# One straight run of 46 expert pairs, and a Silu on ScalarE, in a transformer block with a mixture of experts

## What was changed

ScalarE writes `Silu` of the first product straight into the second product's operand `uu`; its tanh, VectorE's product and the semaphore between them are gone, for the pairs and for the shared units. As the operand is now silu and not twice silu, 4.0 becomes 2.0 in the gates and 0.25 becomes 0.5 for the shared sum. The pairs of both groups are one straight run of 46 on all engines, without loops, and without emptying the pipeline between the groups. Two of VectorE's additions in the first stage come one pair later, and on VectorE a pair's weights come ahead of the additions. The core of it:

```diff
-UNROLL = 4
-LOOPS = (5, 2)
+WEIGHTS = 4
-ADD_AT = ([7, 8, 12, 13], [9, 10, 15, 16, 21, 22])
+ADD_AT = ([8, 9, 12, 13], [9, 10, 15, 16, 21, 22])
...
-                def pair_tanh(r, i, k):
-                    q0 = r * PAIRS + k
-                    act.wait_ge(o.h, shared + UNROLL * i + q0 + 1)
-                    nc.scalar.activation(th[q0 % 2], ps_h[q0 % 2], ACT.Tanh, scale=0.5).then_inc(o.t, 1)
+                def pair_silu(q):
+                    act.wait_ge(o.h, shared + q + 1)
+                    act.wait_ge(o.used, RING + shared + q - 1)
+                    nc.scalar.activation(uu[q % 2], ps_h[q % 2], ACT.Silu).then_inc(o.u, 1)
...
-                for r in range(GROUPS):
-                    bring(r, 0, 0)
-                    bring(r, 0, 1)
-                    pair_tanh(r, 0, 0)
-                    bring(r, 0, 2)
-                    with act.Fori(0, LOOPS[r]) as i:
-                        for k in range(UNROLL):
-                            pair_tanh(r, i, k + 1)
-                            out_rows(r, i, k)
-                            bring(r, i, k + 3)
-                            store(r, i, k)
...
+                bring(0)
+                bring(1)
+                pair_silu(0)
+                bring(2)
+                for q in range(ROUTED):
+                    if q + 1 < ROUTED:
+                        pair_silu(q + 1)
+                    out_rows(q)
+                    if q + 3 < ROUTED:
+                        bring(q + 3)
+                    store(q)
...
-                def activations(n, slot):
-
-                    dve.wait_ge(o.t, n + 1)
-                    nc.vector.scalar_tensor_tensor(uu[slot], th[slot], 1.0, ps_h[slot],
-                                                   ALU.add, ALU.mult).then_inc(o.u, 1)
...
-                    with dve.Fori(0, LOOPS[r]) as i:
-                        for k in range(UNROLL):
-                            pair_activations(r, i, k)
-                            pair_weights(r, i, k + UNROLL - 1)
...
+                for q in range(WEIGHTS - 1):
+                    pair_weights(q)
+                for q in range(ROUTED):
+                    if q + WEIGHTS - 1 < ROUTED:
+                        pair_weights(q + WEIGHTS - 1)
+                    k = q - PAIRS
+                    if k in ADD_AT[f]:
+                        add_part(f, 0, ADD_AT[f].index(k))
...
+                for q in range(ROUTED):
+                    if q + 2 < ROUTED:
+                        pair_transposes(q + 2)
+                    if q + 1 < ROUTED:
+                        pair_hidden(q + 1)
+                    else:
+                        hidden(late, xT[shared // NH])
+                        hidden(late + 1, xT[shared // NH])
+                    pair_products(q)
```

More of the change, by code:

```diff
@@ L310, in build @@
         work = sb("work", [P, 2 * RING, CHUNK])
-        th = [work[:, i, :] for i in range(RING)]
         uu = [work[:, RING + i, :] for i in range(RING)]
@@ L393, in build @@
         more_rows = more_xT.rearrange("p (t d) -> p t d", d=D)
-        w12c = [region_c[:, i, :].rearrange("p (a f) -> p a f", a=2) for i in range(UNROLL)]
+        w12c = [region_c[:, i, :].rearrange("p (a f) -> p a f", a=2) for i in range(WEIGHTS)]
         qp_f = sb("qp", [P, PARTS * SEQ // 2])
@@ L480, in build @@
             o.h = sem(f"f{f}_hidden")
-            o.t = sem(f"f{f}_tanh")
             o.u = sem(f"f{f}_act_ready")
@@ L639, in pairs, with load @@
                 o = ffn[f]
-                def load(r, i, k):
-                    q0 = r * PAIRS + k
-                    if k >= 2 or r:
-                        sp.wait_ge(o.pt, UNROLL * i + q0 - 1)
-                    rows = sorted_x[r].rearrange("(j t p) d -> j p t d", p=P, t=2)
-                    sp.dma_start(xld[q0 % 2][:, :, :], rows[bass.ds(UNROLL * i + k, 1)].rearrange(
-                        "j p t d -> (j p) t d")).then_inc(o.xl[q0 % 2], 16)
-                for r in range(GROUPS):
[L652 to L656, removed]
-                        for k in range(UNROLL):
-                            load(r, i, k + 2)
-                    for k in range(UNROLL * LOOPS[r] + 2, PAIRS):
-                        load(r, 0, k)
+                def load(q):
+                    r, k = q // PAIRS, q % PAIRS
+                    if k == 0:
+                        for s, count in moved(MOVES * SCATTERS[GROUPS * f + r], MOVES):
+                            sp.wait_ge(s, count)
+                    if q >= 2:
+                        sp.wait_ge(o.pt, q - 1)
+                    rows = sorted_x[r].rearrange("(j t p) d -> j p t d", p=P, t=2)
+                    sp.dma_start(xld[q % 2][:, :, :], rows[k]).then_inc(o.xl[q % 2], 16)
+                for q in range(ROUTED):
+                    load(q)
             constant_rows()
@@ L936, in run_ffn, with silu @@
                 late, late_units = shared + ROUTED, NH * CHUNKS - shared
-                def tanh(n):
+                def silu(n):
                     act.wait_ge(o.h, n + 1)
-                    nc.scalar.activation(th[n % RING], ps_h[n % RING], ACT.Tanh, scale=0.5).then_inc(o.t, 1)
+                    act.wait_ge(o.used, n + 1)
+                    nc.scalar.activation(uu[n % RING], ps_h[n % RING], ACT.Silu).then_inc(o.u, 1)
                 if f:
                     for n in range(4):
-                        tanh(n)
+                        silu(n)
                         if n == 1:
@@ L951, in run_ffn @@
                         for n in range(2):
-                            tanh(4 + 2 * (c - LAST_CHUNKS[0]) + n)
+                            silu(4 + 2 * (c - LAST_CHUNKS[0]) + n)
                     if f == 0 and c == GC + 1:
@@ L960, in run_ffn @@
                     exps(f, 1)
[L962 to L968, removed]
-                                         ACT.Copy).then_inc(o.pe, 1)
-                def pair_tanh(r, i, k):
-                    q0 = r * PAIRS + k
-                    act.wait_ge(o.h, shared + UNROLL * i + q0 + 1)
-                    nc.scalar.activation(th[q0 % 2], ps_h[q0 % 2], ACT.Tanh, scale=0.5).then_inc(o.t, 1)
@@ L976, in out_rows @@
[L976 to L990, removed]
@@ L992, in run_ffn, with bring @@
-                for r in range(GROUPS):
-                    bring(r, 0, 0)
-                    bring(r, 0, 1)
-                    pair_tanh(r, 0, 0)
-                    bring(r, 0, 2)
-                    with act.Fori(0, LOOPS[r]) as i:
-                        for k in range(UNROLL):
-                            pair_tanh(r, i, k + 1)
-                            out_rows(r, i, k)
-                            bring(r, i, k + 3)
-                            store(r, i, k)
[L1003 to L1011, removed]
+                def bring(q):
+                    act.wait_ge(o.pt, q + 1)
+                    act.wait_ge(o.h, shared + q - 1)
+                    nc.scalar.activation(xTp[q % 2][:, :], ps_tp[q % 2][:, 0:2 * P],
+                                         ACT.Copy).then_inc(o.pe, 1)
@@ new lines, in pair_silu, with out_rows @@
+                def pair_silu(q):
+                    act.wait_ge(o.h, shared + q + 1)
+                    act.wait_ge(o.used, RING + shared + q - 1)
+                    nc.scalar.activation(uu[q % 2], ps_h[q % 2], ACT.Silu).then_inc(o.u, 1)
+                def out_rows(q):
+                    act.wait_ge(o.used, RING + shared + q + 1)
+                    act.wait_ge(o.ys[q % 2], 16 * (q // 2 + 1))
+                    nc.scalar.activation(ysb[q % 2].rearrange("p t d -> p (t d)"),
+                                         ps_y[q % 2][:, 0:2 * D], ACT.Copy).then_inc(o.ye, 1)
@@ new lines, in store @@
+                def store(q):
+                    act.wait_ge(o.ye, 2 + q + 1)
+                    rows = sorted_y[q // PAIRS].rearrange("(j t p) d -> j p t d", p=P, t=2)
+                    act.dma_start(rows[q % PAIRS], ysb[q % 2][:, :, :]).then_inc(o.ys[q % 2], 16)
+                bring(0)
[9 more added lines that the diff above has]
+                    store(q)
+                    if prologue and q - PAIRS in PROLOGUE_PAIRS:
+                        i = PROLOGUE_PAIRS.index(q - PAIRS)
+                        use(None, 0, i, START[i][3])
@@ L1013, in run_ffn @@
                 for m in range(late_units):
-                    tanh(late + m)
+                    silu(late + m)
                     if prologue and m < PROLOGUE_LATE:
@@ L1274, in place @@
                         dve.drain()
-                        nc.vector.tensor_scalar(esum[:, :], esum[:, :], 1.0, 4.0, ALU.add, ALU.mult)
+                        nc.vector.tensor_scalar(esum[:, :], esum[:, :], 1.0, 2.0, ALU.add, ALU.mult)
                         dve.drain()
@@ L1302, in add_shared @@
                     summed = ps_o if f == 0 and n > late else ps_y[0]
-                    nc.vector.scalar_tensor_tensor(rows, summed.rearrange("p (t d) -> p t d", t=CT), 0.25,
```

(111 more changed lines are left out.)

## The computation

```python
def ffn(x):                       # x: 4096 x 128
    gates = softmax(x @ router_w)             # 14 routed experts
    masked = top 2 of gates, divided by their sum + 1e-9
    _ffn = lambda h, W1, W2: silu(h @ W1) @ W2    # 128 -> 256 -> 128, h is x rms-normed, times rms_w
    return sum over routed e of masked[:, e] * _ffn_e(x) + sum of 2 shared _ffn(x)

x = x + 0.5 * ffn(layernorm(x))
x = x + attention(layernorm(x))   # 16 heads of 8, causal, with a position bias
x = x + 0.5 * ffn(layernorm(x))
```

## The kernel as it stood

| what | before |
|---|---|
| time, median of 3 | 1096.56 us |
| profiled execution, its own time | 1093.5 us |
| profiled execution, span of the trace | 1091.8 us |
| mean granted TensorE clock | 0.938 |
| TensorE busy, share of the span | 933.3 us, 85% |
| VectorE busy | 754.5 us, 69% |
| ScalarE busy | 498.9 us, 46% |
| GpSimd busy | 398.8 us, 37% |

### One profiled run, no edit

The page is one execution under the profiler, slowest core; times in us unless marked ns, Lnnn a source line. Parts: engine busy times, 40 slices in busy tenths (PEclk is TensorE's granted clock), DMA queues, the critical chain, the costliest instruction groups (busy, mean ns, idle before and its releaser), DMA issues.

```text
span 1091.8 us, 20505 instructions
## 1 busy us (share of the span) xinstructions
PE 933.3 (85%) x6961; PEld 578.0 (53%) x6961; DVE 754.5 (69%) x1816; ACT 498.9 (46%) x817; POOL 398.8 (37%) x479
## 2 busy tenths in 40 slices
PE   3686779889779999999999999999998856799885
PEld 3455778765333444444444444444443335688753
DVE  5765445856887778887788877888776256467655
ACT  1121435442034666566655656656655512355521
POOL 6665623453572220102201022035302554605564
PEclk9689889989878999999999999999999986999998
DMA  9612434436202042400423004230000012345522
GB/s 300 191 44 64 124 98 134 130 103 167 68 19 49 1 123 47 87 6 1 123 47 83 9 1 123 47 76 17 2 2 17 32 41 76 120 121 153 140 75 61
DMA packets 84252, 85.25 MB, mean 78 GB/s; under 512 B 11732, under 2 KB 73444, under 8 KB 81700
## 3 DMA queue, kind: packets, MB, share of 16 engines
q1 hardware_dynamic: 50842, 55.08, 18.9%
q0 software_dynamic: 8192, 16.79, 5.3%
q10 hardware_dynamic: 25132, 12.26, 3.8%
HBM read 52.48 MB, written 37.45 MB: 82 GB/s over the span
## 4 chain that ended last, share of the span: by engine, by line
PE 53%; DVE 15%; DMA 13%; issue 8%; DVEq 3%; ACT 3%; another core or an unknown queue 2%; POOLq 1%; POOL 1%; ACTq 0%; SPq 0%
PE banks L1897 10%; PE banks L1867 10%; PE banks L1880 10%; DMA region_a<-sorted_y,pos 4%; DVE nmax L1446 4%; PE banks L1796 4%; DMA region_c<-sorted_y,pos 3%; PE banks L1783 3%; PE banks L1714 3%; DMA region_b<-sorted_y,pos 2%; PE banks L1870 2%; PE banks L1883 2%; PE banks L1697 2%; DVE nmax_late_keys L1446 2%
## 5 line engine op out<-in xcount | busy, mean ns | idle before, releaser
L1078 ACT ACTIVATE work<-banks 128x1024 f32<-128x1024 f32 (+3 forms) x384 | 300.8, 812 | 225.6 <-PE banks L1883 166.6
L1446 DVE TENSOR_REDUCE nmax<-banks 128x1 f32<-128x512 f32 (+3 forms) x432 | 271.8, 665 | 52.4 <-PE banks L1870 24.9
L1867 PE MATMUL banks<-ks,qs 75*128 75x512 bf16 (+3 forms) x576 | 177.4, 339 | 11.4 <-DVE nmax L1446 5.3
L1294 DVE SCALAR_TENSOR_TENSOR work<-work,banks 128x512 f32<-128x512 f32 x156 | 106.3, 685 | 102.1 <-ACT work L974 50.1
L1897 PE MATMUL banks<-work,vaug 128*9 128x512 f32 (+3 forms) x1536 | 162.8, 496 | 2.1 <-ACT work L1078 2.1
L1880 PE MATMUL banks<-qs,ks 78*128 78x512 bf16 (+3 forms) x576 | 156.2, 333 | 8.1 <-ACT work L1078 3.2
L807 POOL DMA_INDIRECT sorted_x<-region_b,pos x112 | 111.0, 991 | 127.4 <-DVEq L1252 63.5
L1446 DVE TENSOR_REDUCE nmax_late_keys<-banks 128x1 f32<-128x384 f32 (+3 forms) x176 | 109.3, 638 | 43.3 <-PE banks L1870 38.4
L1796 PE MATMUL banks<-region_c,work 128*128 128x128 f32 x736 | 106.1, 290 | 33.5 <-DVE work L1294 27.1
L1867 PEld LDWEIGHTS banks<-ks,qs 75*128 75x128 bf16 x576 | 55.7, 99 | 129.2 <-DVE nmax L1446 60.8
L1796 PEld LDWEIGHTS banks<-region_c,work 128*128 128x128 f32 x736 | 94.4, 200 | 40.9 <-DVE work L1294 20.3
(11 more groups left out here) (188 smaller groups left out, 1185.4 us busy)
## 6 DMA issues: line engine op xcount, KB each, us to landing
xld<-sorted_x SPq DMA_DIRECT2D x92, 128.0 KB
sorted_y<-ysb ACTq DMA_DIRECT2D x92, 128.0 KB
qs<-q_scr SPq DMA_DIRECT2D x36, 192.0 KB
ks<-k_scr SPq DMA_DIRECT2D x36, 192.0 KB
q_scr<-qp SPq DMA_DIRECT2D x15, 256.0 KB
region_c<-q_scr SPq DMA_DIRECT2D x12, 192.0 KB
region_c<-k_scr SPq DMA_DIRECT2D x12, 192.0 KB
k_scr<-kp SPq DMA_DIRECT2D x9, 256.0 KB
```

The source lines that it names most:

```text
L1078: nc.scalar.activation(pT[s % 2][pair][:, :, 0:w], ps_s[pair][:, :, 0:w], ACT.Exp).then_inc(s_e, 1)
L1294: nc.vector.scalar_tensor_tensor(uu[slot], th[slot], 1.0, ps_h[slot], ALU.add, ALU.mult).then_inc(o.u, 1)
L1446: nc.vector.tensor_reduce(dst, ps_in_turn[SLOT["bank", u * NB + n]][:, 0:len(pieces) * w].rearrange("p (h j) -> p h j", j=w), axis=AXX, op ...
L1867: last = mm(dst, qs[g][0:PASS1_ROWS, h, it * P:(it + 1) * P], ks[g][0:PASS1_ROWS, h, j0:j0 + w], start=True, stop=not diagonal)
```

## Timing with the edit

Faster: a run takes 2.3% less time than it did.

| what | before | after |
|---|---|---|
| time, median | 1094.79 us (10 runs of that job) | 1066.22 us (10 runs) |
| ratio | | 0.9771, 95% interval 0.9721 to 0.9820 |
| profiled execution, its own time | 1093.5 us | 1072.53 us |
| profiled execution, span | 1091.8 us | 1070.8 us |
| mean granted TensorE clock | 0.938 | 0.931 |

What follows compares the result with a forecast made beforehand. It took the end to hang on how early the second expert stage's group 0 ends, gathers following. Some 18 us there and 16 us in the first stage, plus 3 us for ScalarE: 1097 - 34 + 3, near 1064 us, range 1040 to 1086.

Steps and rivals of the forecast that it cites:

- largest term: Expert stages: group 0's 23 pairs go from about 3.0 to 2.4 us each through a shorter chain, 14 us a stage.
- Silu in the shared units: Before the pairs: VectorE loses 0.69 us in each of 16 and 8 shared units, perhaps a third on the path, 3 us a stage.
- What bounds the kernel: Second expert stage: gathers run from group 0's last store almost to the end, so how early group 0 ends counts; no size.
- VectorE's additions: VectorE's order in the expert stages: additions that wait for gathers no longer stand before an activation; no size of its own.
- boundary term: Between the two groups of pairs: without loops the pipeline is no longer emptied there, 1 to 2 us.
- The table loads: ScalarE: it must change between Exp and Silu some six times, allowed 3 us as a cost.
- The way to the other side: Pairs: straight code read only once pauses in every pair, 0.5 us more in each of 92, 1120 us; slower given 0.08.

## Review

### Why the prediction was right in its sum and wrong in its largest term

The kernel became 25 us faster (ratio 0.9771), by a second job 28 us (0.9744); 33 us were forecast (1064 from 1097) and the median came at 1066.22. The direction and the size of the whole were right; the terms add up to 1066 rather than to the 1064 that was written (1097 - 34 + 3). The largest term was not right. That the sum came out all the same is luck: what the pairs did not give came from places that the prediction priced too low or at nothing.

**The main cause, priced too low: Silu in the shared units.** The shared experts' work, which stands before and after the pairs, got 3 us a stage in the prediction, and the pairs of sorted tiles (46 a stage, 23 in each of group 0 and group 1) 15 to 16. With Silu in the shared units alone, while the pairs kept tanh, VectorE's product and their loops, the kernel took 0.9822 of the time before (0.9772 to 0.9872), 20 us less. With Silu in the pairs too, loops kept, it took 0.9875 (0.9805 to 0.9944): nothing more that can be measured. Silu in the pairs alone was not run. Attention's key products began at 243.2 us with Silu in the shared units alone, against 255.9 and 252.7 in two traces of the kernel before. All six traces with Silu in the shared units have that landmark at 235.3 to 243.2, all five with tanh at 250.9 to 256.6. The chain of waits of the kernel before shows how two pieces of it arise (start, length, what). First, ahead of the pairs, where VectorE works out group 1's places and scales the experts' weights in its own order:

```profile
81.92 0.39 DVE esum L1270
...
83.32 0.69 DVE work L1294
84.01 0.27 DVEq L1124
84.28 0.26 DVE w L1123
...
84.68 0.69 DVE work L1294
85.37 0.27 DVEq L1124
85.63 0.26 DVE w L1123
...
86.04 0.69 DVE work L1294
```

The shared unit's product (L1294) stands between other work on VectorE, and TensorE needs it for the unit's second product. With Silu on ScalarE it does not wait for VectorE there, and the pairs start 4.7 us earlier (94.1 against 98.8; 3 us was forecast, so this term was nearly right in the first stage). Second, behind the pairs, which the prediction did not count:

```profile
238.21 1.23 DVE kp L1517
239.62 0.70 DVE work L1294
...
240.46 2.04 PE banks L1714 x8
242.50 1.72 PE banks L1930 x8
244.30 1.20 ACTq L1027
```

A late shared unit's product waits behind 4 us of splitting keys on VectorE (235.4 to 239.4), TensorE waits for it, then ScalarE, and ScalarE is the one that stores the keys. In the change the chain has no such item and the key store starts at 228.27. From group 0's last copy to attention's first product it is 80.0 us instead of 84.0. With Silu in the shared units alone these two pieces are 4.3 and 3.6 us of the 12.7 up to attention. The other 4.8 us are group 0's pairs, which that run leaves as they were; its 68.3 us there are those of the repeated trace of the kernel before (68.2), so this part is the scatter of single traces. In the second stage the shared units ahead of the pairs gave under 1 us instead of 3: from the end of attention's products to the pairs 40.9 us against 41.5, and the traces of the two kinds overlap.

**The step that failed: the 23 pairs of group 0 from 3.0 to 2.4 us each, 14 us a stage.** They went from 73.1 to 66.6 us in the first stage and from 69.4 to 64.6 us in the second, and when both kernels were profiled again only from 68.2 to 65.2 and from 69.3 to 67.5. In sum that is 5 to 11 us instead of 28. The prediction took it that a shorter chain between the two products would absorb late engines. But the slowness beside the scatters is not one of that chain: with Silu everywhere and the loops kept, group 0 of the second stage still took 68.9 us, and 11 to 14 pairs were done when the last scatter had been issued in all but one of the traces, whatever the kernel. Without group 1's scatters in that stage the same 23 pairs took 54.1 us in the kernel before and 54.3 in the changed one. So there the scatters cost 15 and 10 us, and the tanh, the VectorE product and the loops nothing beside that. The exception is a first stage of the changed code in which 20 pairs were done at the last of 32 scatters. The changed kernel's timeline in a pause beside the scatters (columns: start, length, instruction, idle time before and its releaser):

```profile
103.44 1.16 PE L1732 MATMUL banks<-xTp,region_c 128*128 128x128 f32 x8 [1.78 <-ACT xTp L959]
...
108.41 0.60 ACT L965 ACTIVATE work<-banks 128x512 f32<-128x512 f32 x1 [5.02 <-remote]
109.16 2.05 PE L1744 MATMUL banks<-region_c,work 128*128 128x128 f32 x8 [4.55 <-issue]
...
110.06 0.76 DVE L1330 COPY region_c<-w 128x512 f32 x2 [6.40 <-remote]
```

The product is done at 104.6; ScalarE starts its Silu only at 108.41, after 5.02 us in which it waits for nothing that the trace knows, and VectorE stands for 6.40 us at the same time. What the scatters do to these engines (transfers, descriptors or the reading of instructions) was not separated. In a like pause of the kernel before, in which ScalarE stood 5.03 us up to 146.80, the DMA view has no packet on the instruction queues from 140 to 148.5 us, which speaks against the reading of instructions there.

**What bounds the kernel: right in the two traces compared, but one of three limits.** The prediction said that the end hangs on when group 0 of the second stage has stored its last rows, since gathers follow one another from there to the end. The span ended 115.5 us after group 0's last output copy before and 115.3 us after it in the change. In the other traces it is 110.7 to 129.6 us, and two other limits show. When the kernel before was profiled again, the chain over its last 50 us was TensorE's late shared units (118.6 us). And with Silu in the shared units alone group 0's last copy came at 957.5, 2 us behind the change, yet the span ended 10.9 us later, because GpSimd stood 14.04 us until group 1's last pair was stored:

```profile
1005.81 2.79 DMA region_a<-sorted_y,pos
...
1009.06 0.35 DVE xs L1157
...
1010.44 0.70 DVE work L1297
...
1011.27 1.13 PE banks L1798 x8
...
1023.28 1.82 DMA sorted_y<-ysb
...
1025.85 0.94 POOL region_c L824
```

The chain passes from a gather to VectorE's additions of gathered rows (L1157), from them to a pair's product behind them (L1297), and from the product to TensorE. The prediction named this place (VectorE's additions, which wait for gathers, would no longer stand before an activation) and gave it no price. From group 0's last output copy to group 1's it took 65.4 us there. In the change it took 49.1, although VectorE stood up to 7.3 us for one gather. Over all traces it is 52.1 to 65.4 us with tanh in the pairs and 48.7 to 54.2 with Silu; how much of that is the additions was not separated.

**The straight run: the boundary term is about right, the rest stays open.** The prediction gave 1 to 2 us a stage to the joining of the groups and nothing to the turns of the loops. The three traces with joined groups have 64.6, 66.3 and 67.5 us for group 0 in the second stage, the six others that kept the scatters 68.7 to 69.7. Yet with Silu the joined run (0.9744) and two separate straight groups (0.9746) measured alike. Writing the loops out in the kernel before, with nothing joined, took 0.9762 of the time (0.9707 to 0.9818), with the groups joined and tanh kept 0.9884 (0.9846 to 0.9922). So Silu (0.9822 in the shared units alone, 0.9875 everywhere with loops) and the straight code each bring half of the whole or more when alone, and they do not add. The traces locate the first gain. They do not locate the second: the profiled execution with written-out loops was the slowest of its four runs (1087.36 us against 1072.87 to 1080.31). Its one stretch that is clearly shorter is attention, 643.9 us from its first product to the second stage's pairs against 651.1 and 650.9 in the kernel before, and the edit leaves attention alone. Why straight code alone is worth 2.4%, and why joining cost with tanh, stays open.

**The table loads: counted as 3 us, seven more of 1.283 us appeared.** That is 9 us of ScalarE's time. With Silu in the shared units alone the loads are eight as well, and the kernel still gained 20 us; how much of them lies on the path was not measured. The Trainium skill, "ScalarE: Activation LUTs", section "Table sets: the hidden batching unit", says that exp and tanh share a set of tables and that functions should be batched by set. The traces agree: one load before with tanh and Exp in turn, eight with Silu.

**The way to the other side: did not come.** Straight code that pauses in every pair was put at 1120 us (0.5 us in each of 92 pairs is 46 us, which on the sum of 1066 gives 1112). Past the scatters the change's pairs run at 2.0 to 2.2 us, 177 matmuls in 19.5 us and 158 in 18.9, no slower than the 2.2 us of the second stage before.

### What to carry to other kernels

Ask of an instruction that leaves an engine not only which chain gets shorter, but what else stood around it in that engine's order: here a 0.69 us product behind key splits, weight scaling and additions held TensorE, and leaving it out of 64 shared units alone gave 20 us, to which the 92 pairs added nothing that could be measured. Before a slow stretch is put down to a dependency chain, compare it with the same code where its neighbour is silent: a cut that left the scatters out put group 0 at 54 us in both kernels. Do not take the end of one trace's chain for the only limit: here three stood within some 10 us of each other. And where single traces of the same code differ by 3 to 6 us, attribute by landmarks that separate all traces of one kind from all of the other, and do not expect parts to add.

### What the runs showed of the hardware

Beside 32 indirect scatters from GpSimd, which took 45 to 50 us (29 to 31 us of it busy), a pipeline of pairs that otherwise goes at 2.0 to 2.2 us each went at 2.9 to 3.8 us in all stretches but one (2.3 us), with ScalarE and VectorE both standing still, for 5.02 and 6.40 us in the pause shown. A load of ScalarE's tables took 1283 ns each time, with 0.02 us between the Silu ahead of it and the load. The granted clock of TensorE in those stretches was 0.76 to 0.90 (0.96 in the one at 2.3 us a pair) and 1.00 in most of those behind them. Behind a pause of 4.55 us a group of eight matmuls that elsewhere takes 1.06 us took 2.05 us, about twice as long, as at the lower of the clock's two levels.
